# Fourteen tables picked by matmul in place of twelve, twelve gathered, in a DLRM interaction tower

**Trace summary.** One profiled execution on the slowest core, in us unless ns is written; L12 is line 12 of the kernel. 1 busy time (PEld: TensorE's weight loads), 2 busy tenths in 40 slices (PEclk: granted clock), 3 DMA queues, 4 the chain that ended last, 5 costly groups with the idle time before them and its releaser, 6 DMA issues.

```text
span 106.4 us, 3493 instructions
## 1 busy us (share of the span) xinstructions
PE 98.4 (92%) x1552; PEld 83.5 (78%) x1552; DVE 58.1 (55%) x87; ACT 51.7 (49%) x83; POOL 60.8 (57%) x63
## 2 busy tenths in 40 slices
PE   6999997999999999999999989999999999639982
PEld 6976663887888888889989879888889998538970
DVE  5599997699996897997301434280009320052000
ACT  5087999699299399299301041042014220133131
POOL 2077877777778778778877777777777000000000
PEclk9999999999999999999999999999999999999999
DMA  2999499897797892899122221222222000000000
GB/s 41 224 344 396 126 271 390 176 380 282 225 319 253 288 313 71 259 308 342 47 69 51 55 55 49 55 55 68 62 54 51 25 0 6 6 0 6 0 0 1
DMA packets 6369, 15.23 MB, mean 143 GB/s; under 512 B 1745, under 2 KB 2257, under 8 KB 6354
## 3 DMA queue, kind: packets, MB, share of 16 engines
q1 hardware_dynamic: 4418, 11.07, 30.9%
q0 software_dynamic: 1792, 3.67, 12.2%
q10 hardware_dynamic: 144, 0.26, 1.6%
HBM read 15.00 MB, written 0.00 MB: 141 GB/s over the span
## 4 chain that ended last, share of the span: by engine, by line
PE 76%; ACT 8%; DMA 6%; issue 4%; DVE 2%; SPq 2%; ACTq 0%
PE mlp_ps L480 18%; PE mlp_ps L468 16%; PE mlp_ps L527 13%; PE prod_ps L509 12%; PE mlp_ps L560 7%; DMA table_raw<-in_picked_dram 6%; PE turn_ps L496 5%; ACT onehot L346 3%; ACT distance L339 3%; PE mlp_ps L567 2%; PE turn_ps L521 2%; ACT table_hi L358 2%; DVE grams L293 1%; DVE features L252 1%; DVE grams L295 0%
## 5 line engine op out<-in xcount | busy, mean ns | idle before, releaser
L240 POOL DMA_INDIRECT rows<-in_tbl_dram,ids_all x56 | 60.0, 1071 | 20.8 <-issue 16.8
L271 DVE TENSOR_SCALAR onehot<-ids_wide,row_of 128x1024 fp32r<-128x1024 int32 (+1 forms) x47 | 28.4, 671 | 0.9 <-DMA ids_wide<-in_picked_ids_dram 0.9
L468 PE MATMUL mlp_ps<-onehot,table_hi 128*128 128x512 f32 (+1 forms) x112 | 26.6, 374 | 1.0 <-ACT onehot L346 0.5
L480 PE MATMUL mlp_ps<-onehot,table_lo 128*128 128x512 f32 (+1 forms) x112 | 24.9, 364 | 0.1
L468 PEld LDWEIGHTS mlp_ps<-onehot,table_hi 128*128 128x128 f32 x112 | 18.3, 189 | 5.9 <-DVE onehot L271 1.5
L480 PEld LDWEIGHTS mlp_ps<-onehot,table_lo 128*128 128x128 f32 x112 | 18.9, 188 | 4.2 <-DVE table_lo L257 0.9
L257 DVE TENSOR_TENSOR table_lo<-table_raw,table_hi 128x1024 fp32r<-128x1024 f32 (+1 forms) x13 | 14.6, 1133 | 4.4 <-ACT table_hi L358 2.8
L509 PE MATMUL prod_ps<-features 128*27 128x27 f32 x1024 | 12.9, 195 | 1.7 <-issue 1.3
L293 DVE STREAM_TRANSPOSE grams<-prod_ps 128x832 f32<-128x832 f32 x4 | 4.2, 1050 | 17.9 <-PE prod_ps L509 17.9
L509 PEld LDWEIGHTS prod_ps<-features 128*27 128x27 f32 x1024 | 10.8, 108 | 3.9 <-issue 2.7
L373 ACT COPY features<-mlp_ps 128x512 f32<-128x512 f32 (+1 forms) x14 | 8.1, 579 | 11.8 <-PE mlp_ps L480 11.8
(11 more groups left out here) (29 smaller groups left out, 53.1 us busy)
## 6 DMA issues: line engine op xcount, KB each, us to landing
table_raw<-in_picked_dram SPq DMA_DIRECT2D x11, 512.0 KB, 6.1
ids_wide<-in_picked_ids_dram SPq DMA_DIRECT2D x5, 512.0 KB, 4.9
w_sb<-in_W_top_dram SPq DMA_DIRECT2D x4, 256.0 KB, 4.8
rows<-in_tbl_dram,ids_all POOLq DMA_INDIRECT x56, 4.4
table_raw<-in_picked_dram SPq DMA_DIRECT2D x2, 256.0 KB, 4.8
w_sb<-in_W_top_dram SPq DMA_DIRECT2D x1, 512.0 KB
ids_wide<-in_picked_ids_dram ACTq DMA_DIRECT2D x1, 256.0 KB, 4.5
ids_wide<-in_picked_ids_dram SPq DMA_DIRECT2D x1, 256.0 KB, 5.9
```

Source lines behind the costliest of these rows:

```text
L240: nc.gpsimd.indirect_dma_start(out=rows[t % 2][:, slot - FIRST_G, :], out_offset=None, in_=tables[table], in_offset=bass.IndirectOffsetOnA ...
L271: nc.vector.tensor_scalar(compared(i, c), ids_of(i), row_of[:, first_row(i) + c:first_row(i) + c + 1], None, ALU.is_equal).then_inc(onehot ...
L468: nc.tensor.matmul(acc(i, begin, end), table_hi[i % 2][:, c, :], onehot_of(i, c)[:, SIDE * begin:SIDE * end], start=(n == 0), stop=False, ...
L480: last = nc.tensor.matmul(acc(i, begin, end), table_lo[i % 2][:, c, :], onehot_of(i, c)[:, SIDE * begin:SIDE * end], start=False, stop=(n ...
```

**Starting point.**

| what | before |
|---|---|
| median of 3 runs | 108.16 us (107.8 to 111.27) |
| the profiled execution's own time | 108.27 us |
| span in the profile | 106.4 us |
| TensorE matmul busy | 98.4 us (92%) |
| TensorE weight load busy | 83.5 us (78%) |
| GpSimd busy | 60.8 us (57%) |
| VectorE busy | 58.1 us (55%) |
| ScalarE busy | 51.7 us (49%) |
| granted TensorE clock | 1.0 in every slice |
| moved by DMA | 15.23 MB |

**Reference program.**

```python
# vocabularies: ten tables of 12500 or 125000 rows, twelve of 1000
# (1, 2, 4, 5, 11, 13, 14, 16, 22 to 25) and four of 1250 (7, 12, 18, 21)
e = jnp.stack([tbl_0[ids[:, 0]], ..., tbl_25[ids[:, 25]]], axis=1)      # 512 x 26 x 128
all_emb = jnp.concatenate([bottom_output[:, None, :], e], axis=1)       # 512 x 27 x 128
z = jnp.einsum('bfd,bgd->bfg', all_emb, all_emb)[:, _TRIU_I, _TRIU_J]   # 512 x 351
h = jnp.concatenate([z, bottom_output], axis=1)                         # 512 x 479
h = jnp.maximum(h @ W_top1 + b_top1, 0.0)                               # 512
h = jnp.maximum(h @ W_top2 + b_top2, 0.0)                               # 256
y = h @ W_top3                                                          # 1
```

**Change tried.** Tables 7 and 12 (1250 rows, 10 chunks each) are picked on TensorE as the third couple instead of gathered. Twelve tables stay gathered, so a tile has three turns of four features. The tail's order is rewritten for three turns per tile. The one-hot matrices of the two extra chunks lie in memory that the first layer's weights use afterwards, so the load of these weights waits until the third couple is picked. The raw, high and low table buffers grow from 8 to 10 chunks.

```diff
--- before.py
+++ after.py
@@ -16,7 +16,10 @@
 CHUNKS = FEATURES // FIRSTS_PER_CHUNK
 CHUNK_ROWS = FIRSTS_PER_CHUNK * BANDS
 BIAS_ROW = CHUNK_ROWS
-PICKED = [1, 2, 4, 5, 11, 13, 14, 16, 22, 23, 24, 25]
+SMALL = [1, 2, 4, 5, 11, 13, 14, 16, 22, 23, 24, 25]
+BIG = [7, 12]
+BIG_COUPLES = [2]
+PICKED = SMALL[:4] + BIG + SMALL[4:]
 PICKS = len(PICKED)
 WHOLE = PICKS - 2
 PARTS = [(i, 0, 2) for i in range(WHOLE)] + [(WHOLE, 0, 1), (WHOLE + 1, 0, 1), (WHOLE, 1, 2), (WHOLE + 1, 1, 2)]
@@ -24,9 +27,8 @@
 COUPLES = PICKS // 2
 GATHERED = [f for f in range(TABLES) if f not in PICKED]
 ORDER = PICKED + GATHERED
-PICK_ROWS = 1000
-RPP = BIG_RPP = -(-PICK_ROWS // 128)
-BIG_COUPLES = []
+SMALL_ROWS, BIG_ROWS = 1000, 1250
+RPP, BIG_RPP = -(-SMALL_ROWS // 128), -(-BIG_ROWS // 128)
 RAWS = 3
 WARM_UP = 14
 NARROW = (0, 1)
@@ -75,9 +77,8 @@
     return i if leads(i) else i - 1
 
 
-AFTER_PICK = {2: [(0, 0)], 3: [(0, 1)], 4: [(0, 2)], 5: [(0, 3)], 6: [(1, 0)], 8: [(1, 1)], 9: [(1, 2)]}
-TAIL_TURNS = [(1, 3), (2, 0), ("z", 0), (2, 1), (2, 2), (2, 3), ("z", 1), (3, 0), (3, 1), ("z", 2), (3, 2), (3, 3),
-              ("z", 3)]
+AFTER_PICK = {2: [(0, 0)], 3: [(0, 1)], 5: [(0, 2)], 6: [(1, 0)], 7: [(1, 1)], 9: [(1, 2)], 10: [(2, 0)]}
+TAIL_TURNS = [(2, 1), (2, 2), ("z", 0), (3, 0), (3, 1), ("z", 1), (3, 2), ("z", 2), ("z", 3)]
 TURN_ORDER = [rows for i in range(PICKS) for rows in AFTER_PICK.get(i, [])] + TAIL_TURNS
 PLACE = {what: n for n, what in enumerate(TURN_ORDER)}
 BY_ACT = [n < len(TURN_ORDER) - len(TAIL_TURNS) for n in range(len(TURN_ORDER))]
@@ -100,13 +101,13 @@
 
         ids_all = sb("ids_all", [128, TILES, TABLES], i32)
         ids_wide = [sb(f"ids_wide{i}", [128, 2, BATCH], i32) for i in range(2)]
-        row_int = sb("row_int", [128, RPP], i32)
-        row_of = sb("row_of", [128, RPP])
-        minus_row = sb("minus_row", [128, RPP])
+        row_int = sb("row_int", [128, RPP + BIG_RPP], i32)
+        row_of = sb("row_of", [128, RPP + BIG_RPP])
+        minus_row = sb("minus_row", [128, RPP + BIG_RPP])
         distance = sb("distance", [128, 2, BATCH])
-        table_raw = [sb(f"table_raw{i}", [128, RPP, DIM]) for i in range(RAWS)]
-        table_hi = [sb(f"table_hi{i}", [128, RPP, DIM], f32r) for i in range(2)]
-        table_lo = [sb(f"table_lo{i}", [128, RPP, DIM], f32r) for i in range(2)]
+        table_raw = [sb(f"table_raw{i}", [128, BIG_RPP, DIM]) for i in range(RAWS)]
+        table_hi = [sb(f"table_hi{i}", [128, BIG_RPP, DIM], f32r) for i in range(2)]
+        table_lo = [sb(f"table_lo{i}", [128, BIG_RPP, DIM], f32r) for i in range(2)]
         onehot = [sb(f"onehot{i}", [128, RPP, 2, BATCH], f32r) for i in range(2)]
         bottom_t = sb("bottom_t", [128, BATCH])
         rows = [sb(f"rows{i}", [128, FEATURES - FIRST_G, DIM]) for i in range(2)]
@@ -116,6 +117,8 @@
         bands = [sb(f"bands{i}", [128, CHUNKS, CHUNK_ROWS]) for i in range(2)]
         pairs = [sb(f"pairs{i}", [128, CHUNKS, TILE]) for i in range(2)]
         ident = sb("ident", [128, 128])
+        with nc.sbuf_tensor("onehot_far", [128, BIG_RPP - RPP, 2, BATCH], f32r) as onehot_far:
+            pass
         w1_sb = sb("w1_sb", [128, CHUNKS + 1, HID1])
         w2_sb = sb("w2_sb", [128, HID1 // 128, HID2])
         b2_sb = sb("b2_sb", [128, HID2 // 128])
@@ -132,12 +135,17 @@
         pick_ps = mlp_ps
 
         def first_row(i):
-            return 0
+            return RPP if rpp(i) > RPP else 0
 
         def compared(i, c):
 
             if i in NARROW:
                 return onehot[i // 2 % 2][:, c, i % 2, :]
+            if c >= RPP:
+                return onehot_far[:, c - RPP, :, :]
             return onehot[i // 2 % 2][:, c, :, :]
 
         def onehot_of(i, c):
@@ -211,6 +219,7 @@
                     sp.dma_start(ids_wide[1][:], picked_ids[1].partition_broadcast(128)).then_inc(wide_in[1], 16)
                 if i == 5:
                     sp.dma_start(bottom_t[:], bottom_turned).then_inc(bottom_in, 16)
+            sp.wait_ge(picked_done, 2 * BIG_COUPLES[-1] + 2)
             for c in range(CHUNKS + 1):
                 sp.dma_start(w1_sb[:, c, :], w1[128 * c:128 * c + 128, :]).then_inc(w1_in, 16)
             sp.dma_start(w2_sb[:], w2.rearrange("(c p) n -> p c n", p=128)).then_inc(mlp_in, 16)
@@ -223,7 +232,10 @@
         @block.gpsimd
         def _(pool):
 
-            nc.gpsimd.iota(row_int[:], pattern=[[1, RPP]], base=0, channel_multiplier=RPP).then_inc(row_int_ready, 1)
+            nc.gpsimd.iota(row_int[:, 0:RPP], pattern=[[1, RPP]], base=0, channel_multiplier=RPP
+                           ).then_inc(row_int_ready, 1)
+            nc.gpsimd.iota(row_int[:, RPP:], pattern=[[1, BIG_RPP]], base=0, channel_multiplier=BIG_RPP
+                           ).then_inc(row_int_ready, 1)
 
             nc.gpsimd.memset(ident[:], 0.0).then_inc(ident_zero, 1)
             pool.wait_ge(ident_zero, 1)
@@ -296,7 +308,7 @@
                                     ).then_inc(grams_ready, 1)
 
             nc.vector.memset(h1[:, 0, :], 0.0).then_inc(warm_ready, 1)
-            dve.wait_ge(row_int_ready, 1)
+            dve.wait_ge(row_int_ready, 2)
             nc.vector.tensor_copy(row_of[:], row_int[:]).then_inc(row_of_ready, 1)
             for i in range(2):
                 nc.vector.memset(pairs[i][96:128, :, :], 1.0).then_inc(fills_ready, 1)
@@ -305,21 +317,17 @@
             for i in range(PICKS):
                 pick_operands(i)
             dve.wait_ge(fills_ready, 4)
-            turn_out(PLACE[(1, 3)])
+            turn_out(PLACE[(2, 1)])
             grams_out(0)
-            turn_out(PLACE[(2, 0)])
+            turn_out(PLACE[(2, 2)])
             turn_out(PLACE[("z", 0)])
-            turn_out(PLACE[(2, 1)])
+            turn_out(PLACE[(3, 0)])
             grams_out(1)
-            turn_out(PLACE[(2, 2)])
-            turn_out(PLACE[(2, 3)])
+            turn_out(PLACE[(3, 1)])
             turn_out(PLACE[("z", 1)])
             grams_out(2)
-            turn_out(PLACE[(3, 0)])
-            turn_out(PLACE[(3, 1)])
+            turn_out(PLACE[(3, 2)])
             turn_out(PLACE[("z", 2)])
-            turn_out(PLACE[(3, 2)])
-            turn_out(PLACE[(3, 3)])
             grams_out(3)
             turn_out(PLACE[("z", 3)])
 
@@ -402,7 +410,7 @@
                 nc.scalar.copy(y_sb[:, bass.ts(t, TILE)], mlp_ps[0][0:1, 3, :]).then_inc(y_ready, 1)
 
             act.dma_start(ids_wide[0][:, 0, :], picked_ids[0][0].partition_broadcast(128)).then_inc(first_wide_in, 16)
-            act.wait_ge(row_int_ready, 1)
+            act.wait_ge(row_int_ready, 2)
             nc.scalar.activation(minus_row[:], row_int[:], ACT.Copy, scale=-1.0).then_inc(minus_row_ready, 1)
             act.wait_ge(minus_row_ready, 1)
             for i in range(PICKS):
@@ -434,8 +442,8 @@
             h2_out(1, 0)
             y_out(1)
             h1_out(2, 1)
+            bands_out(3)
             h1_out(2, 0)
-            bands_out(3)
             h2_out(2, 1)
             h2_out(2, 0)
             y_out(2)
@@ -478,7 +486,7 @@
                     if i == 0 and n == HALF:
                         pe.wait_ge(lo_ready, 1)
                     last = nc.tensor.matmul(acc(i, begin, end), table_lo[i % 2][:, c, :], onehot_of(i, c)[:, SIDE * begin:SIDE * end],
-                                            start=False, stop=(n == RPP - 1), skip_group_check=True)
+                                            start=False, stop=(n == rpp(i) - 1), skip_group_check=True)
                 last.then_inc(picked_done, 1)
 
             def copied(n):
@@ -588,41 +596,35 @@
             products(0, 0)
             pick_low(WHOLE + 2)
             pick_high(WHOLE + 3)
-            turn(1, 3)
+            turn(2, 1)
             products(0, 1)
             pick_low(WHOLE + 3)
-            turn(2, 0)
+            turn(2, 2)
             products(1, 0)
             pairs_turn(0)
-            turn(2, 1)
+            turn(3, 0)
             pe.wait_ge(w1_in, 16 * (CHUNKS + 1))
             pe.wait_ge(mlp_in, 48)
             pe.wait_ge(picks_ready, WHOLE + 4)
             layer1(0, 1)
             products(1, 1)
-            turn(2, 2)
             layer1(0, 0)
-            turn(2, 3)
+            turn(3, 1)
             pairs_turn(1)
             layer2(0)
             products(2, 0)
             layer1(1, 1)
             products(2, 1)
-            turn(3, 0)
+            turn(3, 2)
             layer1(1, 0)
-            turn(3, 1)
             pairs_turn(2)
             layer2(1)
-            turn(3, 2)
+            products(3, 0)
             layer1(2, 1)
-            turn(3, 3)
-            layer1_begin(2, 0)
-            layer1_pairs(2, 0)
-            products(3, 0)
-            layer1_pairs(2, 1)
             products(3, 1)
+            layer1(2, 0)
+            pairs_turn(3)
             layer2(2)
-            pairs_turn(3)
             layer1(3, 1)
             layer1(3, 0)
             layer2(3)
@@ -645,10 +647,14 @@
     ids = _np.asarray(inputs["ids"])
```

(15 more changed lines are left out.)

**Estimate beforehand.** The prediction took TensorE to set the pace where the change acts: 108.2 + 9.2 (added matmuls) - 0.9 (transposes removed) = 116.5 us, 7.7% slower. It predicted 116.4 us, between 115.0 and 117.8 us.

**After the run.** The edit cost 7.0% of the run time.

| | before | changed |
|---|---|---|
| median of 10 runs | 108.02 us (107.31 to 111.27) | 116.49 us (114.63 to 118.42) |
| ratio, 95% interval | 1 | 1.0703 (1.0643 to 1.0763) |
| the profiled execution's own time | 108.27 us | 116.16 us |
| span in the profile | 106.4 us | 114.1 us |
| TensorE matmul busy | 98.4 us | 105.8 us |

The change made the kernel 7.0% slower. The ratio leaves disturbed executions out and the medians do not: by the ratio the loss is about 0.0703 x 108.0 = 7.6 us (6.9 to 8.2), which is what the two spans say too (7.7 us).

What follows compares the result with a forecast made beforehand.

Steps and rivals of the forecast that it cites:

- the direction: Whole kernel: 97% chance slower, 2% within 2%, 1% faster by over 2%.
- The main cause: Pick stage, third couple: 40 added wide matmuls at 0.23 us each add 9.2 us on TensorE, in a stretch without a gap.
- The operands keep up: Third couple: VectorE's nine comparisons and two low halves take some 8.9 us, against 9.2 us of matmuls on TensorE.
- The step's other half: Loads: larger ones hide behind three raw buffers; the first layer's weights start loading about 20 us ahead of use.
- Ending the gathers earlier buys nothing: GpSimd: eight gathers removed, 7.8 us in all, gain nothing, since the row shows nobody kept waiting by the last one.
- the strongest way to the other side: TensorE from 60 us on: gathers beside its rows stretch them; ending them 8 us earlier returns 6 us or more, about 110 us.
- Fewer transposes, 0.9 us: TensorE: the eight removed gathers' transposes go; four cost 0.44 us, eight 0.9 us.
- The gaps move and do not vanish: Reordered tail: gaps of 0.98 and 1.62 us at 90.7 and 93.8 us, released by no engine, move; nothing counted.

**Why the prediction was right, and which step of it missed.**

I forecast 116.4 us between 115.0 and 117.8; 116.49 us was measured, and the direction was sure. Point by point:

**The main cause: 40 more wide matmuls on a TensorE without gaps. Right.** The step was 40 x 0.23 = 9.2 us, all of it in the pick stage. In the changed kernel ten such matmuls take 2.29 us, and with 40 such matmuls alone added to the kernel before, with no more loads, casts or comparisons, they took 9.2 us of the chain of waits and the kernel took 115.6 us, 6.8% more (5.5 to 8.2), against 7.0% (6.4 to 7.6) for the whole change. The other parts of the change come to about nothing together, because they cancel. The Trainium skill, "TensorE: Matmul & The Clock Gate", section "Back-to-back issue gap", gives a sustained spacing of about 131 ns for matmuls of 512 columns in a real kernel and about 216 ns for an isolated one; this trace, with float32r operands and the granted clock at 1.0 (2.4 GHz), has 229 ns in an unbroken stream, so here it is near the second figure and the measurement decides.

**"The operands keep up": missed by 1.2 us in the trace.** The step compared sums: 8.9 us of VectorE against 9.2 us of TensorE for the couple. But VectorE delivers in the order nine comparisons and then the low half (the low float32r part of the first table). It began them 4.0 us ahead of TensorE and had the first low half ready 7.5 us later, and TensorE, which needs 2.3 us for its pass over the high half, wanted it 1.1 us before that. TensorE stood idle 0.67 us before the low matmuls and about 0.5 us within the high ones. With two comparisons taken from VectorE there, the couple took 9.25 us instead of 10.45, but no gain of the whole kernel was measured (115.9 us). The wait is real in the trace; what it costs in the end isn't settled, since most of it came back in the products' rows and the intervals are about 1 us wide on either side. The step's other half held: the first layer's weights were loaded from 52.5 us on and first used at 74.7 us.

**"Ending the gathers earlier buys nothing": wrong, by about 1.5 us in the traces.** I read it from the row that shows nobody waiting for a gather. A gather also slows TensorE's small product matmuls while it runs: 128 of them, the products of half a tile, took up to 1.83 us beside gathers and 1.28 us after. In the changed kernel three of eight halves begin while gathers run in place of six, 12.8 - 11.3 = 1.5 us less over the eight. Both directions were run: 24 gathers that nobody needs behind the last one cost about 2.9 us (1.2 to 4.6), and eight gathers fewer in the kernel before gave 0.7 us (0.2 to 1.2). I had named this as the strongest way to the other side, and its mechanism holds, but at 6 us or more it was over-sized by far: in the rows looked at only products are stretched, and they are 13 us in all.

**Fewer transposes, 0.9 us. Right in size by the rows:** four take 0.44 us in both traces and there are eight fewer. It was not run alone.

**"The gaps move and do not vanish": right here, in part by luck.** Gaps in TensorE's timeline that no engine releases add up to 2.9 us before and 2.8 us after, at other places. But their sum isn't fixed: 2.4 us with only the 40 matmuls added, 3.4 us with eight gathers fewer in the kernel before, 1.3 us with 24 gathers added, and 0.6 us with the third couple cut to two chunks. That it stayed within 0.1 us under this change was luck, and a sum that moves by 1 to 2 us from kernel to kernel blurs every effect of about 1 us told here.

Worked from the traces: 9.2 (matmuls) + 1.2 (waits for VectorE) - 0.9 (transposes) - 1.5 (products) = 8.0 us against 7.7 us between the spans. The forecast of 8.3 us left out two terms, +1.2 and -1.5, that almost cancel: the number was nearer than its reasons. The rewritten tail was not separated by a run; behind the first product the traces leave it about 0.3 us at most, once ten transposes and the shorter products are taken off.

**What to carry to other kernels.**

Where one engine runs without a gap, price a change by what it adds to that engine: here 9.2 us of TensorE work bought 8 us of GpSimd time that nobody waited for. Then look for what busy sums hide, the order in which a supplier delivers (8.9 us against 9.2 us still left a wait of 1.2 us), and for an engine off the path that slows the one on it by running beside it: compare the same instructions with and without the neighbour before writing "this buys nothing". A stage that is shortened can uncover a transfer that it hid: with the third couple cut to two chunks, the next turn waited 3.5 us for its gathers in the trace.

**What the runs showed of the hardware.**

**Gathers stretch small matmuls; twelve larger ones kept their time.** 128 matmuls of 27 columns: 1.28 us alone, 1.81 to 1.91 us beside GpSimd's indirect DMAs (DMA share 0.15 and 0.20 in two of the halves). Twelve matmuls of 128 columns: 1.60 us both ways. Gathers are not the only cause: with two comparisons taken from VectorE, one half took 1.63 us though no gather ran and the DMA share was 0.00. What stretches them, no run here tells.

**Gaps at nearly fixed counts of TensorE instructions.** In the kernel before, the gaps at 91.70 and 95.43 us are 122 + 6 = 128 matmuls apart, each with its weight load: 256 instructions. In the changed kernel those at 76.21 and 79.94 us have 3 + 12 + 113 = 128 matmuls between them, again 256, and in the kernel before with the 40 matmuls alone added there are 10 + 118 = 128. Others are a few short: 126 from the gap at 72.46 to that at 76.21 us in the changed kernel, and 761 in place of 6 x 128 = 768 from 62.20 to 91.70 us in the kernel before. The rows don't count TensorE's waits, which may make up the difference. The Trainium skill, "Runtime: NRT & Kernel Launch", section "Instruction fetch mechanics", says that instructions come in blocks of 256 and that crossing a block is mostly hidden. The count nearly agrees with the trace; the hiding doesn't in the tail, where the gaps are 0.2 to 1.6 us each and 0.6 to 3.4 us in all, by kernel. That fetching causes them is likely by this count, and wasn't tested by a run.
